# Local attention of a fused decoder: a third projection bank, four heads in a score step, rotary tables made by GpSimd one layer ahead, and new step lists

### Which function is being tuned?

```python
def attn_layer(x, Wqkv, qs, ksc, Wo):
    qkv = x @ Wqkv
    q, k, v = jnp.split(qkv, 3, -1)
    q = l2norm(q) * qs
    k = l2norm(k) * ksc
    q = q * cos * scale + rotate_half(q) * sin * scale
    k = k * cos * inv + rotate_half(k) * sin * inv
    out = local_attention(q, k, v)       # scores, mask, softmax, values
    return out @ Wo
def ffn_layer(x, g, bln, W1, b1, W2, b2):
    xn = (x - mu) / jnp.sqrt(var + 1e-05) * g + bln
    a, gate = jnp.split(xn @ W1 + b1, 2, -1)
    return a * jax.nn.gelu(gate, approximate=False) @ W2 + b2
for i in range(DEPTH):                   # DEPTH = 6
    x = attn_layer(shift_tokens(x), Wqkv[i], q_scale[i], k_scale[i], Wo[i]) + x
    x = ffn_layer(shift_tokens(x), ln_g[i], ln_b[i], W1[i], b1[i], W2[i], b2[i]) + x
```

### What does the change do?

- Projections and turns go round three PSUM banks (3, 4, 5) in one running count over all units; `bank_free` names the event that frees the bank used three steps earlier. The transposes of the probabilities have one bank (2) in place of two.
- A score step covers four heads in place of two: the two score banks hold twice the columns, and each of the steps S, X and E and GpSimd's scaling is done twice a unit in place of four times, on tiles of 768 elements a partition in place of 384. The steps T and C are cut as before.
- There are two homes for the rotary tables of a layer. Those of the first layer are made by VectorE as before; those of the others by GpSimd, in two instructions of 512 elements, before the layer begins. VectorE no longer has a step N.
- The step lists are new and written out for all units. A typical stretch of TensorE's is shown.

```diff
-        L_TAB = c(4 * NT * DH).rearrange("p (i t d) -> p i t d", i=4, t=NT)
+        L_TAB0 = c(4 * NT * DH)
...
-        L_P = [c(2 * NTS * P).rearrange("p (v t n) -> p v t n", v=2, t=NTS) for _ in range(4)]
+        L_P = [c(4 * NTS * P).rearrange("p (v q n) -> p v q n", v=2, q=2 * NTS) for _ in range(2)]
...
+        L_TABS = [x.rearrange("p (i t d) -> p i t d", i=4, t=NT) for x in (c(4 * NT * DH), L_TAB0)]
...
-        S_BANK, PT_BANK, PROJ, PV_BANK = 0, 2, 4, 6
+        S_BANK, PT_BANK, PROJ, PV_BANK = 0, 2, (3, 4, 5), 6
...
-        ORDER = {
-            "pe": "0T0 1S0 2P0 0T1 2P1 0C0 2P2 2P3 0T2 0T3 1S1 2P4 0C1 2P5 1S2 2P6 2P7 1S3 2P8 2P9 1T0 2S0 3P0 1T1 3P1 "
-                  "1T2 1T3 3P2 1C0 1C1 3P3 2F0 2S1 2F1 3P4 2F2 3P5 2F3 3P6 2S2 2F4 2F5 3P7 2F6 2S3 3P8 3P9 2F7",
...
+        STEPS = {
...
+                  "8F7 8S1 9P6 9P7 9P8 9P9 10P0 10P1 8T0 10P2 8T1 10P3 8T2 8C0 8T3 9S0 8C1 10P4 10P5 9S1 10P6 10P7 "
+                  "10P8 10P9 11P0 11P1 11P2 9T0 10S0 9T1 11P3 9T2 11P4 9T3 9C0 9C1 11P5 10F0 10S1 10F1 11P6 11P7 10F2 "
+                  "11P8 11P9 10F3 11S0 10F4 10T0 10F5 10T1 10F6 10T2 11S1 10T3 10F7 10C0 10C1 12P0 11T0 12P1 11T1 "
+                  "12P2 11T2 12P3 11T3 11C0 11C1 12P4 12P5 12F0 12P6 12P7 12P8 12F1 12P9 13P0 12F2 13P1 12F3 13P2 "
...
-        SCORES = PS[:, S_BANK:S_BANK + 2, 0:NTS * QSPAN].rearrange("p v (t z) -> p v t z", t=NTS)
+        SCORES = PS[:, S_BANK:S_BANK + 2, 0:2 * NTS * QSPAN].rearrange("p v (q z) -> p v q z", q=2 * NTS)
...
-        def proj_bank(j):
-            return PROJ + j % 2
+        def proj_bank(u, p):
+            return PROJ[((NJ + NP) * u + p) % 3]
+
+        def bank_free(u, p):
+
+            n = (NJ + NP) * u + p - 3
+            if n < 0:
+                return None
+            w, q = divmod(n, NJ + NP)
+            return (p_t12, NJ * w + q + 1) if q < NJ else (p_v, NV * w + q - NJ + 1) if q < NP else (p_tev, NJ * w + q - NP + 1)
...
-                    if k:
-                        pe.wait_ge(p_max, 2 * k)
+                    step = 2 * u + n
+                    if step:
+                        pe.wait_ge(p_max, 2 * step)
                     for v, r in ((0, 0), (1, 1), (0, 1), (1, 0)):
-                        pe.matmul(PS[sub(r, QS), S_BANK + v, 0:NTS * QSPAN], IDB[half(v), half(v)], Q_BANDS[half(v), b or r, :],
+                        bands = Q_BANDS[half(v), b or r, :].rearrange("p (q z) -> p q z", q=1).to_broadcast([QS, 2, NTS * QSPAN])
+                        pe.matmul(PS[sub(r, QS), S_BANK + v, 0:2 * NTS * QSPAN], IDB[half(v), half(v)], bands,
                                   start=True, stop=False, skip_group_check=True)
...
-                    pe.wait_ge(p_nrm, k + 1)
-                    if k > 1:
-                        pe.wait_ge(p_pte, k - 1)
+                    pe.wait_ge(p_nrm, 2 * u + n // 2 + 1)
+                    if k:
+                        pe.wait_ge(p_pte, k)
                     for c in range(2 * NTS):
-                        mm = pe.transpose(PS[:, PT_BANK + k % 2, sub(c, P)], L_P[n][:, c // NTS, c % NTS, :], IDF[:, :])
+                        mm = pe.transpose(PS[:, PT_BANK, sub(c, P)], L_P[n // 2][:, c // NTS, n % 2 * NTS + c % NTS, :], IDF[:, :])
...
-                    if u > 0:
-                        pe.wait_ge(p_tev, NJ * u)
-                elif p >= 2:
-                    pe.wait_ge(p_t12, NJ * u + p - 1)
+                free = bank_free(u, p)
+                if free:
+                    pe.wait_ge(*free)
...
-                if j < 2:
-                    pe.wait_ge(p_v, NV * u + j + 1)
-                else:
-                    pe.wait_ge(p_tev, NJ * u + j - 1)
+                pe.wait_ge(*bank_free(u, p))
...
-                dve.tensor_reduce(L_NM[n].rearrange("p (v t) -> p v t", v=2), SCORES, AX, ALU.max, negate=True).then_inc(p_max, 1)
+                dve.tensor_reduce(L_NM[n].rearrange("p (v q) -> p v q", v=2), SCORES, AX, ALU.max, negate=True).then_inc(p_max, 1)
...
-            if what == "N":
-                if b == 0 and u > 0:
-                    dve.wait_ge(p_t12, NJ * u)
-                    l1f_tables(dve, i // NS)
-                return
...
+            if what == "N":
+
+                l = u // (2 * NS)
+                pool.wait_ge(w_qks, 16 * l + 16)
+                if l > 1:
+                    pool.wait_ge(p_t12, NJ * 2 * NS * (l - 1))
+                pool.tensor_tensor(L_TABS[l % 2][:, 2 * p:2 * p + 2, :, :], ROPE[:, 2 * p:2 * p + 2, :, :],
+                                   QKS[:, 2 * p:2 * p + 2, :].rearrange("p k (t d) -> p k t d", t=1).to_broadcast([P, 2, NT, DH]),
+                                   ALU.mult).then_inc(p_tab, 2)
```

More of the change, by code:

```diff
@@ L829, in build @@
         L_CX = c(NPAIR * TS).rearrange("p (h n) -> p h n", h=NPAIR)
-        L_P = [c(2 * NTS * P).rearrange("p (v t n) -> p v t n", v=2, t=NTS) for _ in range(4)]
+        L_P = [c(4 * NTS * P).rearrange("p (v q n) -> p v q n", v=2, q=2 * NTS) for _ in range(2)]
         L_PK = [c(2 * NTS * P).rearrange("p (v t n) -> p v t n", v=2, t=NTS) for _ in range(4)]
-        L_NM, L_SM, L_RS = [[c(2 * NTS) for _ in range(4)] for _ in range(3)]
+        L_NM, L_SM, L_RS = [[c(4 * NTS) for _ in range(2)] for _ in range(3)]
         L_SS, L_RN = c(2 * NTS * 8), c(2 * NTS * 8)
@@ L846, in build @@
         p_early = [sem("p_early0"), sem("p_early1")]
-        S_BANK, PT_BANK, PROJ, PV_BANK = 0, 2, 4, 6
+        S_BANK, PT_BANK, PROJ, PV_BANK = 0, 2, (3, 4, 5), 6
         NJ, NV = 2 * NTS, NTS
         NP = NJ + NV
-        ORDER = {
[8 rows of a table removed]
-        }
-        START = {
[11 rows of a table removed]
-        }
-        END = {
[17 rows of a table removed]
+        STEPS = {
[89 rows of a table added]
         }
@@ L901, in absolute @@
             at = 2 if step[1].isdigit() else 1
-            return int(step[:at]), step[at], int(step[at + 1:] or 0)
+            return int(step[:at]), step[at], int(step[at + 1:])
         def steps(engine):
[L905 to L910, removed]
+            for step in STEPS[engine].split():
                 yield absolute(step)
@@ L928, in stream, with seen @@
             return u // 2 % NS
-        SCORES = PS[:, S_BANK:S_BANK + 2, 0:NTS * QSPAN].rearrange("p v (t z) -> p v t z", t=NTS)
-        def seen(n):
-            return L_P[n][:, :, :, WIN:P]
+        SCORES = PS[:, S_BANK:S_BANK + 2, 0:2 * NTS * QSPAN].rearrange("p v (q z) -> p v q z", q=2 * NTS)
+        def seen(m):
+            return L_P[m][:, :, :, WIN:P]
         def by_query(x):
-            return x.rearrange("p (v t o) -> p v t o", v=2, o=1).to_broadcast([P, 2, NTS, QSPAN])
-        def proj_bank(j):
-            return PROJ + j % 2
+            return x.rearrange("p (v q o) -> p v q o", v=2, o=1).to_broadcast([P, 2, 2 * NTS, QSPAN])
+        def proj_bank(u, p):
[6 more added lines that the diff above has]
+            return (p_t12, NJ * w + q + 1) if q < NJ else (p_v, NV * w + q - NJ + 1) if q < NP else (p_tev, NJ * w + q - NP + 1)
         def half(h):
@@ L977, in attend @@
                         pe.wait_ge(p_tev, NJ * (u + 1))
[L978 to L982, removed]
+                    for q in range(2):
+                        for t in range(NTS):
+                            for v, r in ((0, 0), (1, 1), (0, 1), (1, 0)):
+                                k0 = b * TS + t * P + r * QS
+                                h = 4 * g + 2 * n + q
+                                mm = pe.matmul(PS[sub(r, QS), S_BANK + v, sub(q * NTS + t, QSPAN)], L_QT[half(v), h, k0:k0 + QS],
+                                               L_KT[half(v), h, k0:k0 + QSPAN], start=False, stop=t == NTS - 1, skip_group_check=True)
                     mm.then_inc(p_s, 1)
                 elif what == "T":
-                    pe.wait_ge(p_nrm, k + 1)
-                    if k > 1:
-                        pe.wait_ge(p_pte, k - 1)
+                    pe.wait_ge(p_nrm, 2 * u + n // 2 + 1)
+                    if k:
+                        pe.wait_ge(p_pte, k)
                     for c in range(2 * NTS):
-                        mm = pe.transpose(PS[:, PT_BANK + k % 2, sub(c, P)], L_P[n][:, c // NTS, c % NTS, :], IDF[:, :])
+                        mm = pe.transpose(PS[:, PT_BANK, sub(c, P)], L_P[n // 2][:, c // NTS, n % 2 * NTS + c % NTS, :], IDF[:, :])
                     mm.then_inc(p_pt, 1)
@@ L1018, in l1f_project @@
             if u < 2 and p < NP + NJ:
-                keep_warm(pe, (1, 1)[u], bank=3)
+                keep_warm(pe, (1, 1)[u], bank=7)
             if p < NP:
@@ L1024, in l1f_project @@
                         pe.wait_ge(p_y, 2 * (i - NS) + 3)
-                    if u > 0:
-                        pe.wait_ge(p_tev, NJ * u)
-                elif p >= 2:
-                    pe.wait_ge(p_t12, NJ * u + p - 1)
+                free = bank_free(u, p)
+                if free:
+                    pe.wait_ge(*free)
                 t, q = (p // 2, p % 2) if p < NJ else (p - NJ, 2)
```

(62 more changed lines are left out.)

### Where does the old version spend its time?

How to read it: one execution, slowest core, us unless ns; L and a number is a source line. 1 busy time by engine, 2 the same in 40 slices (tenths; PEclk the granted TensorE clock), 3 DMA queues, 4 the chain that set the end, 5 groups by cost and what they waited for, 6 DMA issues and landing times.

```text
span 819.5 us, 17735 instructions; the slowest of 8 cores (812.1 to 819.5 us)
## 1 busy us (share of the span) xinstructions
PE 760.6 (93%) x6800; PEld 526.5 (64%) x6800; DVE 568.3 (69%) x1172; ACT 520.0 (63%) x951; POOL 368.5 (45%) x469
## 2 busy tenths in 40 slices
PE   8999897899999999999999999999988999899998
PEld 6674384556566666666666666666666888766677
DVE  2869555788878887888788888878773534348322
ACT  1644423687777777877787878777763666525453
POOL 3035306675757575757575757666742000000000
PEclk9999999999999999999999999999997999999999
DMA  5700000222113211321222132212063000410000
GB/s 172 217 2 0 1 2 3 55 60 59 27 45 100 58 28 53 92 59 28 77 66 60 30 82 60 59 51 55 21 175 106 1 0 1 164 42 1 2 1 6
DMA packets 21550, 43.47 MB, mean 53 GB/s; under 512 B 7677, under 2 KB 10972, under 8 KB 20060
## 3 DMA queue, kind: packets, MB, share of 16 engines
q1 hardware_dynamic: 21468, 42.36, 18.9%
HBM read 31.21 MB, written 0.13 MB: 38 GB/s over the span
## 4 chain that ended last, share of the span: by engine, by line
PE 67%; DVE 17%; ACT 7%; issue 6%; POOL 2%; DMA 0%; DVEq 0%; SPq 0%; POOLq 0%; ACTq 0%
PE PS L1030 12%; PE PS L1517 5%; PE PS L1050 5%; PE PS L1528 5%; PE PS L1007 4%; PE PS L160 4%; PE PS L990 4%; DVE ARENA L1201 3%; PE PS L1039 3%; PE PS L117 2%; PE PS L981 2%; DVE ARENA L1204 2%; PE PS L1066 2%; DVE ARENA L603 1%; PE PS L1799 1%
## 5 line engine op out<-in xcount | busy, mean ns | idle before, releaser
L1030 PE MATMUL PS<-WQKV,Y 128*128 128x512 f32 x288 | 156.4, 626 | 10.3 <-DVE ARENA L1201 7.0
L1272 POOL TENSOR_TENSOR ARENA<-ARENA 128x256 f32<-128x256 f32 x192 | 135.4, 726 | 63.3 <-DVE ARENA L1201 63.3
L144 POOL TENSOR_TENSOR LN_R<-LN_S,NHALF 128x2 f32<-128x2 f32 (+1 forms) x32 | 21.4, 677 | 234.5 <-DVE LN_S L139 234.5
L1201 DVE TENSOR_TENSOR ARENA<-PS,ARENA 128x1024 f32<-128x1024 f32 x96 | 116.9, 1217 | 12.8 <-ACT ARENA L1123 12.3
L1259 POOL TENSOR_TENSOR ARENA<-ARENA 128x384 f32<-128x384 f32 x96 | 78.6, 826 | 72.4 <-DVE ARENA L1168 72.4
L1279 POOL TENSOR_TENSOR ARENA<-ARENA 128x512 f32<-128x512 f32 x96 | 98.0, 1042 | 3.7 <-ACT ARENA L1116 1.8
L1123 ACT ACTIVATE ARENA<-PS 128x512 f32<-128x512 f32 x96 | 56.4, 601 | 61.0 <-PE PS L1030 61.0
L1548 ACT ACTIVATE ARENA<-PS,M_B 128x256 f32<-128x256 f32 x96 | 44.7, 474 | 35.6 <-PE PS L1517 35.3
L1039 PE MATMUL PS<-IDF,ARENA 128*128 128x128 f32 x384 | 57.2, 280 | 9.2 <-ACT ARENA L1137 5.4
L1204 DVE TENSOR_REDUCE ARENA<-ARENA 128x8 f32<-128x512 f32 x96 | 64.9, 676 | 0.0
L1007 PEld LDWEIGHTS PS<-ARENA,MOEW 128*64 128x64 f32 x1536 | 48.4, 139 | 24.4 <-ACT ARENA L1086 24.2
(11 more groups left out here) (342 smaller groups left out, 1524.8 us busy)
## 6 DMA issues: line engine op xcount, KB each, us to landing
WQKV<-L1F_qkv SPq DMA_DIRECT2D x12, 768.0 KB, 6.0
MOEW<-MOEW SPq DMA_DIRECT2D x36, 256.0 KB, 3.3
MOEW<-L2F_w SPq DMA_DIRECT2D x4, 1024.0 KB, 7.8
MOEW<-L3F_w SPq DMA_DIRECT2D x4, 1024.0 KB, 7.2
WO<-L1F_wo SPq DMA_DIRECT2D x6, 512.0 KB
W<-L1F_w SPq DMA_DIRECT2D x6, 341.0 KB
MOEW<-MOEW SPq DMA_DIRECT2D x12, 128.0 KB, 3.2
MOEW<-L0F_g SPq DMA_DIRECT2D x1, 1024.0 KB, 8.8
```

The source lines that it names most:

```text
L1030: pe.matmul(PS[:, proj_bank(p), :], tokens(i % NS)[:, t * P:(t + 1) * P], W_QKV[:, g, q, :], start=True, stop=True).then_inc(p_proj, 1)
L1201: dve.tensor_tensor(L_T12[p % 2].rearrange("p k (h d) -> p k h d", h=8), raw, both, ALU.mult).then_inc(p_t12, 1)
L1272: ins = pool.tensor_tensor(qk[:, :, v, :], t1[:, :, v, :], t2[:, :, 1 - v, :], ALU.add)
```

### What were the times without the change?

| | |
|---|---|
| time, median of 3 runs | 822.85 us (821.74 to 839.23) |
| the profiled execution, span of its slowest core | 819.5 us (all cores 812.1 to 819.5) |
| TensorE matmul, busy | 760.6 us, 93% |
| TensorE weight load, busy | 526.5 us, 64% |
| VectorE, busy | 568.3 us, 69% |
| ScalarE, busy | 520.0 us, 63% |
| GpSimd, busy | 368.5 us, 45% |
| chain that ended last, by engine | PE 67%, DVE 17%, ACT 7%, issue 6%, POOL 2% |

### Faster or slower?

Run time went down by 2.4%.

The changed kernel takes 803.42 us against 822.53 us, a ratio of 0.9757 (95% interval 0.9726 to 0.9789): 2.4% or 19 us faster.

A forecast was written before the change was run, and what follows sets the result against it. TensorE was taken to bound the six-layer stage. Of 29 us idle 15 go, stretched projections give 10, transposes cost 8 to 10: about 15 us off 822.85, so 808 us, 8 times in 10 between 793 and 825.

The forecast's parts named there:

- the third bank removes the wait for VectorE's multiplication: In the six layers, projections no longer wait for VectorE's 1.14 us multiplication to free their bank, where lists let them run ahead.
- stretched projections: Projection pairs released by VectorE take 1.13 against 0.86 us; perhaps 40 of 144 stretched by 0.27 us, 10 us to gain.
- 15 of TensorE's 29 us: In the six-layer stage of about 480 us TensorE idles about 29 us, of which 15 were expected to go.
- The condition that the lists must let projections run ahead: The third bank takes the projections' wait away only where the step lists let projections run ahead; no separate size.
- one transpose bank costs 8 to 10 us: Each transpose of probabilities waits for ScalarE's 594 ns copy of the one before; 8 to 10 us lost in the sum.
- The count of neighbours: Where two transposes stand together TensorE loses up to 0.7 us, about once a pair of units, 8 us in all.
- off the path: VectorE saves 15 to 20 us by wider score steps and 8 by tables leaving; not on the path, but frees banks earlier.
- 0.1 us a merged instruction: Estimated fixed part saved of each 535 ns VectorE score instruction, over four instructions and 48 steps: 15 to 20 us.
- nearly all of TensorE's own work stays: In the six-layer stage TensorE's own work hardly shrinks; what can go is waiting.
- The sum: 15 us of idle and 10 of stretched projections gained, less 8 to 10 for transposes: about 15 us, giving 808 us.
- The way to the other side: Single transpose bank and doubled score-to-probability latency stall TensorE over 1 us a unit more than saved: about 832 us.

### Why was the prediction right, and which step of it failed?

The measured outcome, 803.4 against 822.5 us, has one main cause: a third PSUM bank for projections, under step lists written to use it. On core 3 TensorE's idle time before projections fell from 10.3 to 0.7 us and their busy time from 155.9 to 143.9. With that bank alone taken away, the changed kernel took 843.2 us, and TensorE stood idle 27.6 us before its projections where it had stood 0.7. The bank doesn't act alone: the same banks (three for projections, one for transposes) in the kernel before, with its old lists, made that slower (850 us), and banks with new lists, but without the wide steps and GpSimd's tables, took 835.6 us, slower than the kernel before. The lists were written for the whole, so the parts' prices (33 to 40 us the bank, 11 the wide softmax, 5 to 17 the tables) don't add up to 19, and none of the mixed kernels had lists of its own. What each part could be worth with lists made for it wasn't tried, nor were the new lists alone, nor the wide steps and GpSimd's tables alone in the kernel before; so how the 19 us divide among the parts stays open.

**That the third bank removes the wait for VectorE's multiplication, idle and inside "busy".** The mechanism was right, and so was the size inside "busy": 10 us were forecast of stretched projections, and they lost 12.0 us of busy time on core 3. The idle time was over-estimated. 15 of TensorE's 29 us were to go; 9.6 went before the projections, but waits for GpSimd's scalings and for the feed-forward's store grew in their place, and the whole fell by 5 us (31 to 26). The condition that the lists must let projections run ahead fits the runs too: the banks' change under the old lists cost 28 us. That run took away a transpose bank as well, though, and the third projection bank by itself did cut the idle time before projections there, from 10.3 to 4.3 us.

**That one transpose bank costs 8 to 10 us.** Over-sized as a wait: the wait of a transposition for ScalarE's copy of the one before came to 0.8 us on core 3. In the new lists only 6 of the 96 transpositions stand directly behind another; between the rest there is at least one other step. Under the old lists the same bank cost 18.9 us of waits. The count of neighbours that I took from the lists was of places where TensorE could wait, not of waits. What a second transpose bank would be worth in the changed kernel isn't known, as no bank is left for it; with two projection banks only, it was worth 6 us (843.2 against 836.9, the latter one execution).

**That VectorE's shortening is "off the path", freeing banks earlier.** This is the step that failed: VectorE's shorter work stood in the sum as nothing. The saving was under-estimated (0.1 us a merged instruction; the rows show 0.13 to 0.16, so 28 us over the four groups, with the tables' 7.6 us about the 35 us by which VectorE's total fell), and its place was wrong. With the softmax alone back in halves on VectorE, ScalarE and GpSimd the kernel took 814.3 us, and VectorE's share of the chain that ended last rose from 17% to 33%. With the tables alone back on VectorE it took 820.7 us behind the first feed-forward step, and 808.2 to 809.7 us ahead of it. Behind that step they delayed the layer norm, TensorE waited 10.7 us more for it on core 3, and after three of these waits its granted clock fell (6.8 us of full clock lost there from 190 to 600 us, none in the changed kernel). An engine that is busy 80 of 100 us is not off the path. Even in the changed kernel the chain leaves TensorE five times in the stage for 17.5 to 19 us, of which 12.4 to 12.8 are VectorE's. A part of it, core 3:

```profile
226.11 0.62 DVE ARENA L1248
226.72 0.43 issue
227.16 0.68 DVE ARENA L1251
227.83 1.10 DVE ARENA L1248
228.93 0.54 issue
229.47 0.47 DVE ARENA L1277
229.95 1.13 DVE ARENA L1248
```

On the merged instructions the trace can be held against the Trainium skill, page "VectorE: DVE Perf Modes", section "The TRN2 errata — SBUF-src ops pay a fixed extra latency per instruction": it gives a float32 `tensor_tensor` of N elements (N + 151) / 0.96 ns. This trace agrees: 558 and 958 ns were measured for 384 and 768 elements, the formula gives 557 and 957.

**That nearly all of TensorE's own work stays.** Right, against the look of the rows. The score matmuls' busy time fell by 17 us, but with only TensorE's score step back in halves the kernel took 802.4 us, as fast as with it whole.

**The sum.** 808 us was forecast and 803.4 measured: a gain of 15 against 19. That these are so near is in part luck. The transposes' price of 8 to 10 us, most of which doesn't show, and the value of VectorE's time, entered as nothing, both made the forecast gain too small; the idle time that was to go, 15 us where the whole fell by 5, made it too large. The way to the other side, stalls by the single transpose bank up to 832 us (808 and 1 us for each of 24 units), is what happens with the old lists, and more so (850 us).

### What carries over to other kernels?

Before a buffer is moved from one use to another, ask what order of work uses it: here taking the third projection bank away cost 40 us under lists that let projections run ahead, and giving it at the price of a transpose bank cost 28 us under the old ones. Work that leaves an engine with 80% load is worth what its place on the chain is worth, not its length: 2.1 us of tables cost 3 to 4 us a layer behind the step that starts a norm, and 1 to 2 us ahead of it. Part of such a price can be the clock that falls after the wait. And a busy sum of short overlapping matmuls is no price; only a run in which that part alone is undone shows it.

### What did the runs show of the hardware that wasn't expected?

- VectorE and GpSimd slow each other. With the tables made by VectorE just ahead of the first feed-forward step, its 128x256 multiplication of two SBUF tensors took 412 ns at least and 1259 ns in the median of 20, and GpSimd was scaling at the time; with the tables just behind that step, where GpSimd was mostly done, the median was 413 ns. GpSimd's 128x512 scaling took at most 1047 ns in all 96 of the changed kernel and up to 1226 ns in the run with the tables ahead. VectorE's 128x1024 multiplication with one input in PSUM stayed between 1181 and 1225 ns in all 96 of the changed kernel, where GpSimd is busy two thirds of the stage. The Trainium skill, page "SBUF — State Buffer", section "Who interferes with whom", says that a VectorE instruction with two SBUF inputs contends with a GpSimd instruction that reads SBUF, and that one with at most one SBUF input, outside the 2-port performance modes, doesn't; both halves of that agree with this trace.
- The granted clock fell in the stage's opening. On core 3 of the changed kernel TensorE was busy 6.27 of 10 us from 130 to 140 us at a clock of 1.00, and from 140 to 160 us the clock was 0.78. The kernel before was busy 7.41 of the same 10 us, and the changed kernel with all banks as before 7.76; both kept 1.00. On core 2, the slowest after the change, it was 0.80 in the same stretch:

```profile
140.00:160.00 20.00, 13.93 (x90) 10.27 (x89) 11.17 (x16) 8.28 (x15) 13.15 (x17) 0.80 0.11 27
```

  A value between the two levels of 1.2 and 2.4 GHz is a mean over time at both. On core 2 the clock was already at 0.89 from 100 to 120 us, where TensorE was busy all the time, so the opening is not the only place where it falls. Cores of the changed kernel at a mean clock of 0.991 spanned 791.9 to 793.0 us and those at 0.977 and 0.981 800.6 and 799.4. The kernel before had a spread too (812.1 to 819.5 us), so of this the change gives back 3 us at most: the median of the spans fell by 22 us and the slowest core's by 19. This reading isn't tested by a run of its own.
- The changed kernel also loads fewer of ScalarE's activation tables: 58 in place of 70, of 1283 ns each, in the stage on core 3, 15 us of ScalarE. What that is worth was not isolated.
